# A Mamba scan kernel: TensorE's two transpose jobs per state in halves, taken in turn

## The diff under test

In the states whose u is transposed, TensorE did four transposes for half 0 of u, four for half 1, and then the eight of the sum. Now it does four for half 0 of u, four of the sum (those into the first bank of `y_ps`), four for half 1 of u, and the other four of the sum. Where B is broadcast the order is as it was. The waits themselves are the same ones; that on `hc_done` now stands ahead of the wait on `h_done` for half 1.

```diff
--- before.py
+++ after.py
@@ -1382,17 +1382,16 @@
                               start=(k == 0), stop=True)
                 mm.then_inc(filled, 1)
 
-            def flip_u(b, c, s):
+            def flip_u(b, c, s, half):
 
                 at = index(b, c, s)
                 mine, made = (POOL_U, ut_by_pool) if s in POOL_U else (ACT_U, ut_by_act)
                 pe.wait_ge(made, ut_count(mine, b, c, s))
-                for half in range(NH):
-                    pe.wait_ge(h_done, u_free(at, half))
-                    for k in range(TB):
-                        mm = flip(u_ps[:, u_slot(at, half), k * P:(k + 1) * P],
-                                  u_t[:, ut_slot(mine, b, c, s), k, half * P:(half + 1) * P], start=(k == 0), stop=True)
-                    mm.then_inc(ut_flipped, 1)
+                pe.wait_ge(h_done, u_free(at, half))
+                for k in range(TB):
+                    mm = flip(u_ps[:, u_slot(at, half), k * P:(k + 1) * P],
+                              u_t[:, ut_slot(mine, b, c, s), k, half * P:(half + 1) * P], start=(k == 0), stop=True)
+                mm.then_inc(ut_flipped, 1)
 
             def flip_y(b, use):
 
@@ -1455,21 +1454,23 @@
                 at = k % (TB // NH) * DI + half * P
                 return y_ps[:, k // (TB // NH), at:at + P]
 
-            def sum_states(b, c, s):
-
-                pe.wait_ge(hc_done, state(b, c, s))
+            def sum_states(b, c, s, part):
+
+                if part == 0:
+                    pe.wait_ge(hc_done, state(b, c, s))
                 blocks = [(k, half) for k in range(TB) for half in range(NH)]
                 at = index(b, c, s)
-                if s == 0:
+                if s == 0 and part == 0:
                     if outputs(b, c):
                         pe.wait_ge(gated, outputs(b, c))
                     for k, half in blocks:
                         pe.matmul(y_block(k, half), xc[:, half, k * P:(k + 1) * P], d_diag[:, half, :],
                                   start=(k % (TB // NH) == 0 and half == 0), stop=False, skip_group_check=True)
-                for k, half in blocks:
+                for k, half in blocks[part * TB:(part + 1) * TB]:
                     mm = flip(y_block(k, half), hc[:, at % HC_RING, half, k * P:(k + 1) * P],
                               start=False, stop=(s == S - 1))
-                mm.then_inc(summed, 1)
+                if part == NH - 1:
+                    mm.then_inc(summed, 1)
 
             def taps(bank, n, k, column):
 
@@ -1536,11 +1537,11 @@
                      "gn_shift": group_shift, "gn_mean": group_mean, "gn_var": group_var}[name](b, *at)
 
 
-            def feed(b, c, s):
+            def feed(b, c, s, part):
 
                 if s in FLIP_U:
-                    flip_u(b, c, s)
-                else:
+                    flip_u(b, c, s, part)
+                elif part == 0:
                     if s == 0:
                         pe.wait_ge(parts_in, chunk(b, c, 3 * 16))
                     at = index(b, c, s)
@@ -1555,21 +1556,24 @@
                 if use == ("flip_dtx", -1, 0):
                     start_ahead(pe, b_cast, summed)
                     pe.wait_ge(setup_a, 2)
-                    feed(0, 0, 0)
+                    for part in range(NH):
+                        feed(0, 0, 0, part)
                 for part in range(n_parts(use)):
                     extra(0, part, use)
 
             for b in range(B):
                 for c in range(NC):
                     for s in range(S):
-                        if index(b, c, s) > 0:
-                            feed(b, c, s)
-                        if index(b, c, s) >= LAG:
-                            sum_states(*state_at(index(b, c, s) - LAG))
+                        for part in range(NH):
+                            if index(b, c, s) > 0:
+                                feed(b, c, s, part)
+                            if index(b, c, s) >= LAG:
+                                sum_states(*state_at(index(b, c, s) - LAG), part)
                         for part, use in tensor_extras(b, c, s):
                             extra(b, part, use)
             for at in range(N_STATES - LAG, N_STATES):
-                sum_states(*state_at(at))
+                for part in range(NH):
+                    sum_states(*state_at(at), part)
             pe.wait_ge(h_done, state(B - 1, NC - 1, S - 1, NH))
             for use in LAST_USES:
                 for part in range(n_parts(use)):
```

## The program it belongs to

```python
def step(h, inputs):
    dt_t, x_t, B_t, C_t = inputs
    h = h * jnp.exp(dt_t[..., None] * A) + (dt_t * x_t)[..., None] * B_t[:, None, :]
    y = jnp.einsum('bds,bs->bd', h, C_t)
    return (h, y)
...
x = x + _L0_conv_ref(_gn(x))
x = x + _L1_conv_ref(_gn(x), ...)
x = x + _L2_conv_ref(_gn(x), L2_conv_weight, L2_conv_bias)
x = x + _L3_conv_ref(_gn(x), L3_conv_weight, L3_conv_bias)
```

## The kernel as it stood

| what | value |
|---|---|
| time, median of 3 runs | 1820.08 us (1815.51 to 1907.31) |
| time of the profiled execution | 1812.54 us |
| span of the profiled execution, slowest core (core 3) | 1810.7 us (cores: 1799.8 to 1810.7) |
| VectorE busy over the span | 1536.3 us (85%) |
| GpSimd busy | 1481.2 us (82%) |
| ScalarE busy | 1465.9 us (81%) |
| TensorE busy, matmul | 1421.5 us (79%) |
| mean granted TensorE clock of core 3 | 0.941 |

### Profiler output for the unedited kernel

The page is one execution under the profiler, slowest core; times in us unless marked ns, Lnnn a source line. Parts: engine busy times, 40 slices in busy tenths (PEclk is TensorE's granted clock), DMA queues, the critical chain, the costliest instruction groups (busy, mean ns, idle before and its releaser), DMA issues. The chain is left out here.

```text
span 1810.7 us, 26119 instructions; the slowest of 8 cores (1799.8 to 1810.7 us)
## 1 busy us (share of the span) xinstructions
PE 1421.5 (79%) x8500; PEld 1037.5 (57%) x8500; DVE 1536.3 (85%) x1369; ACT 1465.9 (81%) x2811; POOL 1481.2 (82%) x902
## 2 busy tenths in 40 slices
PE   0576787978787777879787898989899898877586
PEld 0244565756565555657565666657566666665332
DVE  5377999998999899889987999998979998999411
ACT  5487999898889888978987998988989798978250
POOL 0067999999999999789997999989989999999300
PEclk9988998999999999989997999999989999999788
DMA  5244332223333323743337333433333332333501
GB/s 126 58 93 105 87 97 90 84 93 100 90 102 94 95 87 99 106 97 95 92 100 130 90 109 87 99 89 90 93 84 100 101 100 79 107 89 100 133 18 64
DMA packets 135611, 169.97 MB, mean 94 GB/s; under 512 B 48046, under 2 KB 66740, under 8 KB 135476
## 3 DMA queue, kind: packets, MB, share of 16 engines
q1 hardware_dynamic: 134452, 166.86, 35.8%
q10 hardware_dynamic: 1024, 1.44, 0.3%
HBM read 148.85 MB, written 14.68 MB: 90 GB/s over the span
## 5 line engine op out<-in xcount | busy, mean ns | idle before, releaser
L796 POOL TENSOR_TENSOR hc<-h,c_sb 128x1024 f32<-128x1024 f32 x512 | 1203.9, 2367 | 136.6 <-DVE h L1683 107.7
L1683 DVE TENSOR_TENSOR_SCAN h<-decay,carry,u_ps 128x512 f32<-128x512 f32 x896 | 1074.2, 1257 | 37.2 <-PE u_ps L1363 29.7
L1035 ACT ACTIVATE decay<-dt,a_neg 128x512 f32<-128x512 f32 x1024 | 668.0, 710 | 9.5 <-DVE h L1683 4.0
L1363 PE MATMUL y_ps<-ident,hc 128*128 128x128 f32 x4096 | 557.8, 281 | 29.5 <-POOL hc L796 29.4
L1363 PEld LDWEIGHTS y_ps<-ident,hc 128*128 128x128 f32 x4096 | 490.1, 146 | 63.0 <-POOL hc L796 42.7
L1363 PE MATMUL u_ps<-ident,u_t 128*128 128x128 f32 x2560 | 381.5, 285 | 115.9 <-DVE h L1683 99.4
L1363 PEld LDWEIGHTS u_ps<-ident,u_t 128*128 128x128 f32 x2560 | 301.1, 145 | 259.2 <-DVE h L1683 128.2
L1023 ACT ACTIVATE u_t<-dtx_t,b_t 128x256 f32<-128x256 f32 x960 | 406.6, 496 | 13.0 <-PE u_ps L1363 12.8
L1666 DVE TENSOR_TENSOR u_ps<-dtx,u_ps 128x1024 f32<-128x1024 f32 x192 | 232.6, 1212 | 54.2 <-PE u_ps L1548 52.9
L1683 DVE TENSOR_TENSOR_SCAN h<-decay,u_ps 128x512 f32<-128x512 f32 x128 | 146.6, 1200 | 26.9 <-PE u_ps L1363 12.5
L776 POOL TENSOR_TENSOR u_t<-dtx_t,b_t 128x1024 f32<-128x1024 f32 x80 | 156.2, 1953 | 0.0
(11 more groups left out here) (189 smaller groups left out, 1207.3 us busy)
## 6 DMA issues: line engine op xcount, KB each, us to landing
c_sb<-bc_dram SPq DMA_DIRECT2D x512, 256.0 KB, 3.3
x_dram<-x SPq DMA_DIRECT2D x16, 256.0 KB, 4.0
padded<-x SPq DMA_DIRECT2D x12, 256.0 KB, 8.8
x_dram<-z SPq DMA_DIRECT2D x6, 512.0 KB, 4.6
edge<-padded SPq DMA_DIRECT2D x96, 32.0 KB
x<-x_dram SPq DMA_DIRECT2D x40, 64.0 KB, 3.6
bc_dram<-cen SPq DMA_DIRECT2D x16, 128.0 KB, 3.4
z<-x_dram SPq DMA_DIRECT2D x4, 512.0 KB, 12.3
```

The costliest lines, as they stand in the source:

```text
L796: pool.tensor_tensor(hc[:, at % HC_RING], h[:, at % H_RING], c_sb[:, at % C_RING:at % C_RING + 1, :].broadcast_to([P, NH, T]), ALU.mult).t ...
L1035: act.activation(decay[:, index(b, c, s) % DECAY_RING, half], dt[:, c % 2, half], ACT.Exp, scale=a_neg[:, at:at + 1]).then_inc(a_made, 1)
L1363: return pe.matmul(dst, src, ident[:, :], is_transpose=True, skip_group_check=True, **flags)
L1683: dve.tensor_tensor_scan(h[:, at % H_RING, place], decay[:, at % DECAY_RING, place], u_ps[:, u_slot(at, place)], start, ALU.mult, ALU.add) ...
```

## A guess before measuring

VectorE and GpSimd were taken to set the scan's pace, TensorE costing VectorE's waits; a third of a possible 40 us, 12 us, came off 1820 us for 1808 us, with 1788 to 1826 us to hold it 8 times in 10.

## Measured

Run time went up by 0.89%.

| | before | after |
|---|---|---|
| median of 8 runs | 1815.32 us | 1832.49 us |
| lowest run | 1812.52 us | 1820.70 us |
| profiled execution, span of the slowest core | 1810.7 us (core 3) | 1831.0 us (core 6) |
| mean granted TensorE clock, median of the cores of each die | 0.940 and 0.942 | 0.925 and 0.919 |

The ratio of the times is 1.0089, with a 95% interval of 1.0064 to 1.0114: the kernel got 0.9% slower, about 16 us. Every ratio here leaves out the executions in which one die was disturbed, so that it needn't be the quotient of two medians.

The account below looks back on a forecast made before the run.

Parts of the forecast that it names:

- VectorE and GpSimd set the pace, and TensorE costs only what VectorE waits for it: In the scan, VectorE and GpSimd are busy 1371.8 and 1381.9 of 1490 us; VectorE waits 95.1 us for TensorE.
- The change adds no work and no wait: On TensorE, four transposes of the sum, 0.52 us, fit an idle hole between the halves of u, 0.57 us in one place.
- Filling the holes brings a third of the 40 us that the 76 waits could shrink by, 12 us: VectorE's 76 waits for broadcasts and transposes: feeds up to 0.52 us earlier, 40 us if all shrink, a third counted: 12 us.
- Half 1 of u comes later, but costs next to nothing, and so does the wait for hc ahead of it: When TensorE doesn't wait, half 1 comes 0.52 us later, about 1.2 us after half 0, roughly VectorE's scan of half 0.
- The strongest way to the other side: TensorE is mostly behind, each of 43 waits for transposes grows by 0.52 us, 1842 us: TensorE mostly behind, not waiting: VectorE's 43 waits for transposes each grow 0.52 us, dragging GpSimd's ring, 22 us lost.

## Looking back

### Why the prediction was wrong

The main cause of the measured outcome: the new order lets TensorE's granted clock fall from 2.4 to 1.2 GHz more often, for 222 us a core in place of 152, and that makes the scan 17 us longer (1606.9 us in place of 1589.9). Three runs show it. With the old order put back in states 18, 19 and 21 alone, the low clock was back at 152.6 us and the time at 0.9966 of the kernel before. With the new order in those three alone, the whole loss was there (1.0090). And with the new order everywhere and eight transposes of zeros added behind states 19 and 21, the low clock lasted 125.3 us and the loss was gone (0.9987), for more work. The old order with the same zeros took 0.9976, so that between the two orders hardly anything was left.

The prediction was 1808 us, a gain of 12 us from the 1820 us of three runs, with 1788 to 1826 us as its range. Measured were 1832.49 us, from 1815.32 us as the median of eight runs: about 16 us lost. It gave 0.88 to a time within 2%, which is where the 0.9% more lies, but on the side that it didn't forecast. Point by point:

- *VectorE and GpSimd set the pace, and TensorE costs only what VectorE waits for it.* Right in the main, but TensorE's lateness also came by way of ScalarE. VectorE's waits for TensorE grew by 8.4 us (93.6 to 102.0 us, means of eight cores over the scan), under half of the 17 us; 5.9 us more were waits for ScalarE's decay (2.4 to 8.2 us), and ScalarE's own waits for transposes of u grew from 13.4 to 23.2 us. In one chunk of core 6 that was followed (the fourth, states 17 to 25), TensorE was at the low clock for 7 us before VectorE lost its first 0.17 us; a low clock costs where TensorE's lateness is handed on. Over the scan the 70 us more at the low clock cost 17 us, 0.24 us for each. That is a mean and no fixed price: with the zeros added to the old order, four cores had 25.8 us less of it in states 19 to 24 and a scan only 0.9 us shorter.
- *The change adds no work and no wait.* This is the step that failed. It held for the list of instructions, not for how long they take. Each was priced at 2.4 GHz, and the clock was left at nothing, though the profile of before had a clock row with digits under 9 and a mean of 0.941: the clock was a term of this kernel already, 152 us a core in the scan. It became 222 us. A hole between the halves (0.57 us in the place that the prediction went by) was not idle time for nothing: with it, TensorE's work was spread over the state. Filled, it came back in a longer piece at the end of the state. Over all chunks and cores in which the clock was high there, TensorE was busy for 1.44 us of state 20's 2.35 us before and 1.10 us after, and its longest idle time in it grew from 0.90 to 1.23 us. In the chunk followed, the clock fell right behind this state, and the nine states took 30.2 us in place of 26.3.
- *Filling the holes brings a third of the 40 us that the 76 waits could shrink by, 12 us.* By the traces this term was mis-sized, too. With the old order in three states the clock is as before, and what is left is the new order in 17 states. VectorE's waits for TensorE's part of u, every idle time counted however short, means of eight cores, fell from 94.9 to 89.8 us, and its waits for GpSimd's hc rose from 7.6 to 12.1 us, most of that in idle times under 0.15 us. So 5.1 us came off, 4.5 us came back with GpSimd, and the scan was 1.6 us shorter in this one pair of executions. The timed runs are not sharp enough to settle it: their ratio of 0.9966, interval 0.9929 to 1.0002, holds both no gain and the 12 us.
- *Half 1 of u comes later, but costs next to nothing, and so does the wait for hc ahead of it.* Right: over the cores whose clock was high in both traces, 381 of the 512 states could be compared, and they sum to 1.6 us less, not more. TensorE did wait longer for hc ahead of its sums (19.1 us before, 34.7 after, means of eight cores), but as long with the old order in three states (33.9 us), where nothing was lost.
- *The strongest way to the other side: TensorE is mostly behind, each of 43 waits for transposes grows by 0.52 us, 1842 us.* The side was right and the mechanism wasn't. These waits stayed the same (41.1 and 41.4 us, means of eight cores). What grew on average was the wait for broadcasts (52.6 to 60.6 us) and for the decay (2.4 to 8.2 us); in the chunk followed, the growth lay behind TensorE at half speed.

The Trainium skill's page "TensorE: Matmul & The Clock Gate", section "A second HAM failure mode: psum-queue depth-cycling", says that short idle times of TensorE between groups of matmuls can be frequent enough to make its clock oscillate between the two levels, at a cost in throughput. The trace agrees in part. The clock went to and fro mostly without a long idle time of TensorE: it fell 26 times in the scan before and 38 times after, mean of eight cores, with 16 and 20 idle times of over 2 us. But the short ones did not become more frequent: all idle times of over 0.15 us went from 282 to 242 a core. What changed is where they lie.

The same page of the Trainium skill, section "Part 4: PE-mode transpose", says that the full clock doesn't engage for TensorE's transpose mode, which all these transposes use. Here the measurement differs, and it decides: adding transposes of zeros alone took the low clock in states 19 to 24 from 119.2 to 28.3 us a core, and with them states 17 to 25 of the chunk followed ran at a granted clock of 1.00 throughout.

### What to carry to other kernels

Where the profile's clock row has digits under 9, a new order of the same matmuls can change their speed as well: look for the places where TensorE is least busy, and ask of each change whether it gathers idle time there into one piece. A small hole in an engine that doesn't set the pace may be worth keeping, and a few instructions that add nothing, put into a long one, can be cheaper than the clock; the kernel before, with the same ones, gained nothing clear of noise (0.9976). What comes off one wait of the leading engine can come back in the next (here 4.5 of 5.1 us as waits for GpSimd's `hc`, in one trace); count that before the sum.

### What was not expected of the hardware

- Transposes of zeros held the clock. With eight of them added behind states 19 and 21, TensorE did more (in states 17 to 25 of one chunk 22.01 us busy, in place of 20.35 us in a kernel without them and with the clock high too), and the kernel with the new order got from a ratio of 1.0089 to 0.9987.
- Half speed for one stretch does harm later than where it lies: the clock was low from 470.3 to 480.5 us of core 6, and VectorE's longest wait, 2.13 us, ended at 486.45 us.
- Besides 1.00 and 0.50 there was a granted clock of 0.81, on cores of one die and, in the two profiled executions that have it, in pairs of cores: on cores 2 and 3 alone in the kernel with the new order in three states alone, and in the kernel before with the zeros added on cores 2 and 3 from 837 us and on cores 0 and 1 from 1429 us. The kernel before with the same transposes of zeros added, the same 70 us on a core of each die, cores 0 and 4 (columns: stretch, its length, busy time of TensorE, its weight loads, VectorE, ScalarE, GpSimd, granted clock, DMA share, GB/s):

```profile
1440.00:1510.00 70.00, 68.50 (x373) 50.45 (x371) 63.21 (x55) 60.50 (x110) 60.73 (x40) 0.81 0.34 88
```

```profile
1440.00:1510.00 70.00, 62.59 (x377) 45.34 (x376) 66.88 (x60) 59.69 (x111) 67.05 (x43) 0.95 0.41 96
```

TensorE is busy for longer at 0.81, and VectorE for less. What brought it about was not tested.
